# A two-layer RWKV block on one core: each engine's order of pieces written out for the first, the repeated and the last slots

### What does this kernel compute?

```python
xa = layernorm(x); sx = token_shift(xa)                      # previous token minus this one
xxx = tanh((xa + sx * maa_x) @ maa_w1)                       # five low-rank mixes
xk, xw, xv, xr, xg = xa + sx * (maa_stack + xxx_j @ maa_w2_j)
w = exp(-exp(time_decay + tanh(xw @ td_w1) @ td_w2))
r, k, v, g = xr @ Wr.T, xk @ Wk.T, xv @ Wv.T, silu(xg @ Wg.T)
for t in range(L):                                           # per head, 16 x 16 state s
    a = k[t][:, None] * v[t][None, :]
    out[t] = r[t] @ (u * a + s)
    s = a + w[t][:, None] * s
x1 = x + (groupnorm_per_head(out) * g) @ Wo.T
xc = layernorm(x1); sx2 = token_shift(xc)
kk = square(relu((xc + sx2 * ffn_maa_k) @ Wfk.T))
y = x1 + sigmoid((xc + sx2 * ffn_maa_r) @ Wfr.T) * (kk @ Wfv.T)
```

### What was edited?

The one list per engine becomes three: `opening` (through step 0 and the first pieces of its neighbours, in an order of its own), `slot(s)` for s from 1 to 13, and `closing`. GpSimd's list is unchanged. In all three lists pieces stand in another order than before. The wait for the product bank no longer names a fixed piece: `hold_x` remembers who used a half last in the order written, and the next user waits for that one's copy. Three smaller edits go with it. `load_gate` of a step also waits for the gating of the step before. The factors `own` are computed once per layer instead of once per step. `receptance_parts`, which may now run ahead of `key_parts`, waits for `xc_ready` and `own_ready` itself. No arithmetic on the data changes.

The diff, cut to its core:

```diff
             def load_gate(s):
                 sp.wait_ge(g_out, nth(16, s, 16))
                 after(sp, (s + 1, g_out, 16, 16))
+                earlier(sp, s, 1, y_ready, 1, 1)
                 sp.dma_start(gate[:, :], g_mid[parity(s)]).then_inc(gate_loaded, 16)
 
...
+            def opening():
+
+                do(load_x, 0)
+                do(load_wa, 0, 3)
+                do(load_s0, 0)
+                do(load_att, 0)
+                do(load_pa, 0)
+                do(weights, 0, 7)
+                do(load_con, 0)
+                do(load_lora, 0)
+                do(load_wa, 0, 2)
+                do(load_wa, 0, 0)
+                do(load_s0, 1)
+                do(load_wa, 0, 1)
+                do(load_x, 1)
+                do(load_att, 1)
+                do(load_v, 0, 0)
+                do(load_x, 2)
+                do(load_v, 0, 1)
+                do(weights, 0, 8)
+                do(load_v, 0, 2)
+                do(load_v, 0, 3)
+                do(load_wc, 0, 3)
+                do(load_v, 0, 4)
+                do(load_v, 0, 5)
...
+            opening()
+            for s in range(1, 14):
+                slot(s)
+            closing()
             sp.wait_ge(x_stored, 16 * STEPS)
...
+            x_kept = [None, None]
+
+            def hold_x(h, signal, count):
+
+                if x_kept[h] is not None:
+                    pe.wait_ge(*x_kept[h])
+                x_kept[h] = (signal, count)
+
             def product(w, src, signal, free):
...
-                turn(x_a, a_turned, lambda h: after(pe, (s - 1, rec_ready, 2, h + 1)))
+                turn(x_a, a_turned, lambda h: hold_x(h, xa_ready, nth(2, s, h + 1)))
 
             def c_turn_mm(s):
                 pe.wait_ge(c_normed, nth(2, s, 2))
-                turn(xn_c, c_turned, lambda h: after(pe, (s + 2, gate_ready, 2, h + 1), (s, wo_kept, 2, h + 1)))
+                turn(xn_c, c_turned, lambda h: hold_x(h, xc_ready, nth(2, s, h + 1)))
...
-                free = lambda h: after(pe, (s - 3, xc_ready, 2, h + 1), (s - 1, gate_ready, 2, h + 1), (s, xa_ready, 2, h + 1))
-                free(0)
+                hold_x(0, td_act, nth(1, s, 1))
                 for c in range(CH):
                     mm = nc.tensor.matmul(ps_x[0:DD, 0, 0:N], td1[:, c, :], cols(xm[0], c), start=(c == 0), stop=(c == CH - 1))
                 mm.then_inc(td_done, 1)
-                pe.wait_ge(td_act, nth(1, s, 1))
                 for h in range(2):
-                    if h:
-                        free(1)
+                    hold_x(h, exp_done, nth(2, s, h + 1))
                     for m in range(2 * h, 2 * h + 2):
                         mm = nc.tensor.matmul(chunk(ps_x, m), td2[0:DD, m * P:(m + 1) * P], tdt, start=True, stop=True)
...
+                product(wa[0], xm[1], k_done, lambda h: hold_x(h, key_ready, nth(2, s, h + 1)))
...
-                product(wa[3], xm[0], g_done, lambda h: after(pe, (s - 2, wo_kept, 2, h + 1), (s + 1, xa_ready, 2, h + 1),
-                                                              (s, rec_ready, 2, h + 1)))
+                product(wa[3], xm[0], g_done, lambda h: hold_x(h, gate_ready, nth(2, s, h + 1)))
...
+                product_by_token(wo, o_ch, wo_done, lambda h: hold_x(h, wo_kept, nth(2, s, h + 1)))
...
+                product(wfk, xk, fk_done, lambda h: hold_x(h, relu_done, nth(2, s, h + 1)))
...
+            def opening():
+
+                do(a_turn_mm, 0)
+                do(lora_mm, 0)
+                do(mix_mm, 0, 0)
+                do(mix_mm, 0, 1)
+                do(decay_mm, 0)
+                do(mix_mm, 0, 2)
+                do(key_mm, 0)
+                do(value_mm, 0)
+                do(mix_mm, 0, 3)
+                do(mix_mm, 0, 4)
+                do(a_turn_mm, 1)
+                do(receptance_mm, 0)
+                do(gate_mm, 0)
+                do(lora_mm, 1)
+                do(mix_mm, 1, 0)
+                do(sum_mm, 0, 0)
+                do(mix_mm, 1, 1)
+                do(decay_mm, 1)
+                do(mix_mm, 1, 2)
...
+            def opening():
+
+                do(a_statistics, 0)
+                do(a_factors, 0)
+                do(a_shift, 0)
+                do(lora_in_add, 0)
+                do(mix_mul, 0, 0)
...
+                do(a_factors, 1)
+                do(mix_mul, 0, 4)
+                do(mix_add, 0, 4)
+                do(a_shift, 1)
+                do(a_statistics, 2)
+                do(scan, 0, 0)
+                do(bonus_key, 0)
+                do(read, 0, 0)
+                do(lora_in_add, 1)
+                do(scan, 0, 1)
+                do(read, 0, 1)
...
+                do(read, 15, 14)
+                do(scan, 15, 15)
+                do(read, 15, 15)
+                do(c_key_in, 14)
+                do(w_mean, 15)
+                do(w_centre, 15)
+                do(w_var, 15)
+                do(c_receptance_in, 14)
+                do(w_reciprocal, 15)
+                do(w_norm, 15)
+                do(c_gate, 15)
+                do(c_gated, 14)
+                do(c_out, 14)
+                do(c_residual, 15)
+                do(c_statistics, 15)
+                do(c_factors, 15)
+                do(c_key_in, 15)
+                do(c_receptance_in, 15)
+                do(c_gated, 15)
+                do(c_out, 15)
 
...
             def own_factors(s):
 
+                if s % LSTEPS:
+                    return
                 act.wait_ge(pc_in, 16 * (layer(s) + 1))
                 act_on(own[:, :, :], pc[:, FFN_K:FFN_R + 1, :], ACT.Copy, scale=-1.0, bias=1.0).then_inc(own_ready, 1)
 
             def key_parts(s):
 
                 act.wait_ge(xc_ready, nth(2, s, 2))
-                act.wait_ge(own_ready, nth(1, s, 1))
+                act.wait_ge(own_ready, layer(s) + 1)
                 act.wait_ge(wo_done, nth(2, s, 2))
                 earlier(act, s, 1, gated, 1, 1)
                 for c in range(CH):
@@ -1069,6 +1480,8 @@
 
             def receptance_parts(s):
                 act.wait_ge(c_turned, nth(2, s, 2))
+                act.wait_ge(xc_ready, nth(2, s, 2))
+                act.wait_ge(own_ready, layer(s) + 1)
                 earlier(act, s, 1, fr_done, 2, 2)
                 for c in range(CH):
...
+            def opening():
+
+                do(a_deviation, 0)
+                do(a_normalise, 0)
+                do(a_affine, 0)
+                do(lora_in_scale, 0)
+                do(lora_tanh, 0)
+                do(decay_tanh, 0)
+                do(decay_exp, 0)
+                do(decay_out, 0)
+                do(a_deviation, 1)
+                do(spread, 0, 0)
+                do(key_keep, 0)
+                do(value_keep, 0)
+                do(value_store, 0)
+                do(a_normalise, 1)
+                do(a_affine, 1)
+                do(rec_keep, 0)
+                do(lora_in_scale, 1)
+                do(gate_keep, 0)
...
```

More of the change, by code:

```diff
@@ L434, in _ @@
[L434 to L460, removed]
+            def opening():
[22 more added lines that the diff above has]
+                do(load_v, 0, 5)
+                do(weights, 0, 10)
+                do(weights, 0, 12)
+                do(load_v, 0, 6)
+                do(load_v, 0, 7)
+                do(load_v, 0, 8)
+                do(load_wc, 0, 2)
+                do(load_v, 0, 9)
+                do(load_v, 0, 10)
+                do(load_v, 0, 11)
+                do(load_u, 0)
+                do(load_att, 2)
+                do(load_v, 0, 12)
+                do(weights, 0, 9)
+                do(load_v_bh, 0)
+                do(load_v, 0, 13)
+                do(load_wc, 0, 1)
+                do(load_v, 0, 14)
+                do(load_x, 3)
+                do(load_v, 0, 15)
+                do(load_v, 1, 0)
+                do(load_pg, 0)
+                do(load_v, 1, 1)
+                do(load_v, 1, 2)
+                do(load_v, 1, 3)
+                do(load_v, 1, 4)
+                do(weights, 0, 6)
+                do(load_wc, 0, 0)
+                do(load_v, 1, 5)
+                do(load_pc, 0)
+                do(load_v_bh, 1)
+                do(load_v, 1, 6)
+                do(load_att, 3)
+                do(load_v, 1, 7)
+                do(load_s0, 2)
+                do(load_ffn, 0)
+                do(weights, 1, 3)
@@ new lines, in slot @@
+            def slot(s):
+                do(load_v, s, 8)
+                do(store_o, s - 1)
+                do(load_gate, s - 1)
+                do(weights, s, 5)
+                do(load_v, s, 9)
+                do(load_o, s - 1)
+                do(weights, s - 1, 14)
+                do(weights, s, 6)
+                do(load_v, s, 10)
+                do(store_x, s - 2)
+                do(load_v, s, 11)
+                do(load_v, s, 12)
+                do(load_v, s, 13)
+                do(load_x, s + 3)
+                do(load_residual, s - 1)
+                do(load_v, s, 14)
+                do(weights, s, 7)
```

(274 more changed lines are left out.)

257 lines of the change are left out of this document (189 added, 68 removed).

### What did one profiled run look like?

How to read it: one execution, slowest core, us unless ns; L and a number is a source line. 1 busy time by engine, 2 the same in 40 slices (tenths; PEclk the granted TensorE clock), 3 DMA queues, 4 the chain that set the end, 5 groups by cost and what they waited for, 6 DMA issues and landing times.

```text
span 1376.8 us, 20260 instructions
## 1 busy us (share of the span) xinstructions
PE 1264.3 (92%) x7360; PEld 933.7 (68%) x7360; DVE 1234.9 (90%) x1123; ACT 626.6 (46%) x1201; POOL 657.0 (48%) x516
## 2 busy tenths in 40 slices
PE   5988799999999999899999999999999999977676
PEld 4876678685776778577786857767786867744333
DVE  3299999999999999799999999999999999999821
ACT  3322255454544455354454535454553645443333
POOL 0146554555555554345545464555645555456300
PEclk9998899999999999999999999999999999988797
DMA  8345564747465565855548493655647363755310
GB/s 346 108 129 143 161 162 123 201 109 196 114 176 155 148 173 151 258 173 161 174 131 222 129 262 112 181 153 152 171 121 205 102 195 108 186 137 164 91 54 13
DMA packets 256659, 215.06 MB, mean 156 GB/s; under 512 B 107184, under 2 KB 240432, under 8 KB 254256
## 3 DMA queue, kind: packets, MB, share of 16 engines
q1 hardware_dynamic: 204336, 191.75, 48.9%
q10 hardware_dynamic: 52224, 22.02, 5.9%
HBM read 176.99 MB, written 36.70 MB: 155 GB/s over the span
## 4 chain that ended last, share of the span: by engine, by line
DVE 44%; PE 31%; DMA 10%; issue 8%; SPq 3%; POOL 3%; ACT 2%; DVEq 0%; POOLq 0%; ACTq 0%
DVE ring L743 19%; PE ps_x L494 12%; DVE ring L750 8%; PE ps_x L503 8%; PE ps_m L543 4%; DVE xm L730 3%; DVE xm L735 3%; SPq L322 3%; DMA x_mid<-x 2%; PE ps_w L595 2%; DMA x<-x_in 2%; DMA out<-x 2%; DMA x<-x_mid 2%; POOL ring L481 2%; PE ps_m L531 1%
## 5 line engine op out<-in xcount | busy, mean ns | idle before, releaser
L481 POOL TENSOR_TENSOR ring<-key,v_rep 128x888 f32<-128x888 f32 x256 | 543.1, 2121 | 31.5 <-DMA v_rep<-v_chan 31.5
L743 DVE TENSOR_TENSOR_SCAN ring<-ps_d,ring 128x896 f32<-128x896 f32 x256 | 516.0, 2016 | 2.0 <-POOL ring L481 2.0
L479 POOL COPY ring<-s 128x8 f32<-128x8 f32 x256 | 125.5, 490 | 609.3 <-DVE ring L750 564.3
L750 DVE TENSOR_TENSOR ring<-ring,rec 128x896 f32<-128x896 f32 x256 | 280.6, 1096 | 2.7
L543 PE MATMUL ps_m<-lor,lora 128*128 128x224 f32 x640 | 141.7, 366 | 14.2 <-DVE xm L730 9.7
L543 PEld LDWEIGHTS ps_m<-lor,lora 128*128 128x128 f32 x640 | 120.2, 193 | 38.9 <-DVE xm L730 15.5
L898 ACT ACT_TABLE_LOAD x81 | 103.9, 1283 | 71.9 <-PE ps_x L494 35.3
L595 PE MATMUL ps_w<-ring,con 128*32 128x224 f32 x2048 | 123.2, 372 | 14.3 <-DVE ring L750 14.3
L503 PE MATMUL ps_x<-w_o,o_ch 128*112 128x512 f32 x256 | 116.8, 610 | 7.2 <-DVE o_ch L798 7.2
L730 DVE TENSOR_TENSOR xm<-ps_m,sx 128x896 f32<-128x896 f32 x80 | 86.4, 1080 | 31.8 <-PE ps_m L543 31.8
L503 PE MATMUL ps_x<-w_fv,kk 128*112 128x512 f32 x256 | 113.7, 597 | 0.0
(11 more groups left out here) (78 smaller groups left out, 1543.5 us busy)
## 6 DMA issues: line engine op xcount, KB each, us to landing
v_rep<-v_chan SPq DMA_DIRECT2D x1024, 112.0 KB, 2.7
v_chan<-v_x ACTq DMA_DIRECT2D x16, 448.0 KB, 4.2
v_head<-v_x ACTq DMA_DIRECT2D x32, 224.0 KB, 5.7
v_bh<-v_head SPq DMA_DIRECT2D x16, 448.0 KB, 3.7
g_mid<-gate ACTq DMA_DIRECT2D x16, 448.0 KB, 3.4
gate<-g_mid SPq DMA_DIRECT2D x16, 448.0 KB, 3.4
o_head<-o_bh SPq DMA_DIRECT2D x16, 448.0 KB, 2.6
o_ch<-o_head SPq DMA_DIRECT2D x16, 448.0 KB, 4.8
```

What stands on the lines that cost most here:

```text
L479: nc.gpsimd.tensor_copy(tile_of(i)[:, :, :, 0], s0[p][:, :, b, jp * PAIR:(jp + 1) * PAIR]).then_inc(kv_done, 1)
L481: nc.gpsimd.tensor_tensor(tile_of(i)[:, :, :, 1:T], over_pair(key[p], b, 0, T - 1), v_rep[:, n % VRING].rearrange("p q (j t) -> p q j t", ...
L743: nc.vector.tensor_tensor_scan(state, decay, state, 0.0, ALU.mult, ALU.add).then_inc(scanned, 1)
L750: tt(tile_of(i), tile_of(i), over_pair(rec[parity(s)], i // PER_SEQ, 0, T), ALU.mult).then_inc(read_done, 1)
```

### How long did it take before?

| | |
|---|---|
| time, median of 3 runs | 1377.04 us (1374.99 to 1377.32) |
| profiled execution, its own time | 1378.65 us |
| its span, first to last instruction | 1376.8 us |
| PE busy | 1264.3 us (92%) |
| DVE busy | 1234.9 us (90%) |
| ACT, POOL busy | 626.6 us (46%), 657.0 us (48%) |
| chain that ended last | DVE 44%, PE 31%, DMA 10%, issue 8% |
| DVE scans (L743), 256 of them | 516.0 us, 2016 ns each |
| DVE reads (L750), 256 of them | 280.6 us, 1096 ns each |

### What was expected?

VectorE and TensorE, both nearly full in the middle, were taken to share the limit, leaving mostly idle time to gain. 1377 us less 15 in the opening and 15 in the slots between gave 1347 us, range 1325 to 1368.

### Faster or slower?

The kernel now needs 3.7% more time.

| | before | after |
|---|---|---|
| time, median | 1377.18 us (1374.99 to 1379.55) | 1428.12 us (1427.27 to 1430.73) |
| ratio | | 1.0373, 95% interval 1.0351 to 1.0395 |
| span of the profiled execution | 1376.8 us | 1425.8 us |
| first scan starts | 74.42 us | 58.44 us |
| last read ends | 1302.06 us | 1352.72 us |

A forecast was written before the change was run, and what follows sets the result against it.

The forecast's parts named there:

- the opening: Before the first scan: moving the decay's copy ahead of the key starts it at about 59 us, gaining 15 us.
- the slots between: From first scan to last read: about half of VectorE's some 30 us idle time goes, a gain of 15 us.
- the end: From the last read to the span's end, 74.7 us: the serial chain stays, no gain counted.
- VectorE's wait for the residual: In the repeated slots: 10.2 us in seven slots, hidden by storing the second half's result three units ahead.
- VectorE's idle time in that part: From first scan to last read: some 30 us idle, of which TensorE leaves room to gain about half.
- The way to a slower kernel that the prediction named: Repeated slot: TensorE or VectorE waits for a copy or transfer, 26 us, about 1388 us; chance of slower 0.10.

### Why was the prediction wrong?

The prediction was 1347 us, a gain of 15 us in the opening, one of 15 us in the slots between, and none at the end. The kernel took 1428.12 us.

- **The opening came out as forecast, for a reason that was only half of it.** A first scan at about 59 us was forecast, from 74.42; it came at 58.44, 16.0 us earlier. The prediction said that the scan waited for the copy of the decay. In the trace before, that copy ended at 73.68 us, but VectorE's own list still had the statistics of step 2 ahead of the scan, up to 74.50, and two mixes of step 1 ahead of those. The change moves the copy to 37.09 us, brings the first product of key and value 6.8 us forward, to 56.16, and puts the mixes behind the scan. No run parts these, and the prediction named only the first two.
- **The end was right within 2 us.** It was counted as unchanged; it went from 74.74 to 73.08 us.
- **The slots between failed: instead of 15 us less they took 66.6 us more**, 1294.28 us from first scan to last read against 1227.64. This is the measured outcome, and two places in the written order make it.
- **The main cause is the residual's load in the sync queue.** The prediction said that the result of the second half is stored three units ahead of the residual's use, and that this hides the wait. It looked at the distance on VectorE only, and there it was right: in one slot VectorE wanted the residual 13.8 us after it had written that result (419.01 to 432.78 us), where it had been 8.0 us before. In the sync queue's new order the store stands early, but the load that overwrites the same buffer stands behind three units' transfers of the replicated value and behind `load_x`. In that slot the queue waited 8.7 us at the store for VectorE's result, then issued the store at 419.03 us, then twelve transfers in 9.96 us, `load_x`, and the residual at 430.18; it took 6.25 us, and VectorE waited until 436.5. Before, only `load_x` stood between the two, and the load was issued 3.8 to 7.0 us behind the store in the repeated slots; now it was 9.9 to 11.2 us. VectorE's wait for the residual grew from 23.8 to 60.0 us where a fall was forecast. With this one load moved ahead of the last unit's transfers and of `load_x`, the changed kernel took 1377.64 us, 50.5 us less; that is more than the 36.2 us by which the wait had grown, because most of the wait that the kernel before had went too (8.6 us were left). Moved ahead of `load_x` alone it took 1406.35 us, so both neighbours share the delay. The longer transfer, 6.6 us at the median for `x_in` after 3.8, was not what the first move mended: there it still took 6.2 us. No run moved the store.
- **The second cause is the place of one small instruction on VectorE.** The prediction took VectorE's work as unchanged and reckoned only with its idle time. The instruction count is the same, 1123, but their busy time grew by 37.3 us. The largest part is the second instruction of `a_factors`, on 112x2 numbers: 0.16 us where it stands directly behind a read, 1.99 us at the median where `w_norm` stands between, because GpSimd's multiply then starts 0.10 us ahead of it and it ends only with the multiply. With `a_factors` put ahead of `w_norm` the changed kernel took 1404.3 us, 23.8 us less, and the group's busy time fell by the same 23.8 us. In the kernel before, `a_factors` put directly behind `w_norm` cost 23.5 us, with nothing else changed.
- **Together these two account for the loss.** With both mended the kernel took 1356.22 us, 1.7% less than the 1378.35 us of the kernel before, and the part from first scan to last read was 1224.84 us, 2.8 us less than before the change. So even without the two faults the slots between gave about 3 us and not the 15 forecast. VectorE's idle time in that part, estimated at some 30 us, had been 37.4 us and fell to 14.6, by more than was hoped; but its busy time there grew by 20.0 us, so what was won came back as longer instructions, such as `lora_in_add`, 17.4 us in all before and 27.2 in that version. Part of that is five instructions more that fall between the first scan and the last read; over the whole span the busy time grew by 16.1 us, at the same count.
- **The way to a slower kernel that the prediction named was half of what happened, with the wrong size.** It had an engine wait in the written order for a copy or a transfer that is not there yet, at 2 us in each of thirteen slots, 26 us, and put the chance of a slower kernel at 0.10. The residual alone cost nearly twice that; the small instruction that is held while it counts as busy was in none of the prediction's terms.
- **TensorE and the waits for its product bank are not the cause.** TensorE was the other full engine before, 97.60 us of 100 in an early stretch, and fell to 93.88 with the change. With both faults mended it rose to 99.11 in the same stretch while its list, its bank waits and the three smaller edits stayed as the change wrote them.

That the small instruction is held by GpSimd agrees with the Trainium skill, "SBUF — State Buffer", section "Who interferes with whom": a VectorE instruction with two SBUF inputs contends with a GpSimd instruction that reads SBUF, and the order of issue decides which of the two blocks. The trace agrees on VectorE's side: the 112x2 instruction took 1.99 us when it started 0.10 us behind a multiply of 2.06. On GpSimd's side the contention shows, the order less plainly: its 128x8 copy, 0.20 us where it starts beside a scan, took 2.21 us until two VectorE instructions with two SBUF inputs were done, although it started 0.06 us ahead of the first of them. The scan, with one input in PSUM, kept its 2.0 us beside the same multiply.

What stays open: what `lora_in_add` and the remaining longer instructions cost was read from the trace and not tried by itself, and what made the residual's transfer longer is not shown.

### What carries over to other kernels?

When pieces are reordered, follow each transfer through the order of the queue that issues it, and not only the distance between producer and consumer on the computing engine: what stands ahead of it in the queue, and what that waits for, decide when it is issued. A store put early in a queue holds everything behind it until its data is there. Where VectorE and GpSimd work side by side, put VectorE's instructions with two SBUF inputs where GpSimd is not about to start, and lay the long ones with a PSUM input over GpSimd's work; a busy time that grows at the same count of instructions is the sign to look for. Check the groups' mean durations before the idle time: here a wait inside an instruction was shown as busy time, not as idle.

### What did the hardware show that was not expected?

- The length of a VectorE instruction of 2 elements per partition went from 0.16 to 1.99 us by standing one 1.08 us instruction later, and this shows as busy time, not as waiting.
- The same conflict in the other direction was free here: GpSimd's copy went from 0.20 to 2.21 us in a stretch where GpSimd had been idle for 3.78 us.
- The issue of one transfer of the replicated value took between 0.55 and 1.22 us in one stretch of the sync queue, so twelve of them, with no wait for GpSimd between them, held the residual back by 9.2 to 10.0 us in three slots.
- In the changed kernel `load_x` and the residual, 448 KB each and issued one behind the other, landed after 5.5 and 6.6 us in the same stretch. In the kernel before, where `load_x` was issued 3.0 to 4.4 us ahead of the residual in three slots that were read, the residual took 3.8 us at the median.
